# Loading the attention input and the residual input at the start of each batch iteration

## The chip, the cores and the metric

The kernel runs on one core of a Trainium2 chip. The metric is the device time of one execution in microseconds (us); lower is better. A core has TensorE (PE, matrix products and transposes), VectorE (DVE), ScalarE (ACT), GpSimd (POOL) and SyncE (SP). In this kernel nearly all transfers between device memory and the on-chip buffer are issued by SP, in the order of its program, into one queue that 16 DMA engines serve.

## The reference

Two layers are applied to x of shape (8, 512, 256), with a condition vector of 64 values for each of the 8 batches. Cut to what matters:

```python
# layer 0, for each batch: attention with 16 heads of 16, then SwiGLU
x = x + a_alpha * attention(gamma * rmsnorm(x) + beta)
x = x + f_alpha * (silu(h @ gate.T) * (h @ hidden.T) @ out.T + out_b)   # h: the second adaptive norm of x
# layer 1
u = (x * scale * rsqrt(mean(x * x) + eps)) @ up.T
h = val * gelu(gate)                  # the two halves of u
y = act_quant(h) @ weight_quant(down).T
return y + x
```

The input x is read twice in layer 0: by the first norm, and by the first residual.

## The kernel before

Layer 0 is a software pipeline over the 8 batches, in iterations i = -1 to 8. Iteration i works on three batches at once: it prepares batch i + 1 (first norm, transposes, q, k and v, which go to device memory and come back stacked), runs the attention of batch i, and finishes batch i - 1 (output projection, first residual, second norm, SwiGLU, second residual). Each iteration has 32 steps z. A table of due times (T_SQ1, T_XN1, T_OT and so on) tells at which step of the three iterations of its life a batch has a piece of work done; every engine walks through the same steps, and semaphores tie the engines together. After it, layer 1 runs as a second pipeline over tiles of 128 rows, which the change does not touch.

The order of the transfers is written by hand, in SP's `iteration`. Two buffers hold the input x of one batch each, 512 KB:

- `xa` feeds the first norm. At step 1 of iteration i, ACT squares xa of batch i + 1 (L558). POOL turns the sums into rstd (L464, L466), DVE scales xa into xn (L714), and PE transposes xn (L1010). On DVE the low part of the attention output of batch i - 1 (L772) stands between the scaling and what follows, and PE waits for it ahead of the same transposes.
- `xr` feeds the first residual of batch i - 1 (L783), at steps 5 and 6 of iteration i, together with `al`, the rows of alpha (L383).

Before the change, `load_xr(i)` and `load_xa(i + 2)` stand in the middle of iteration i. The first waits until the first residual of batch i - 1 has used the buffer, some six steps into the iteration; xr is then read one iteration later. `load_xa(i + 2)` follows it and is read at the start of the next iteration.

Around them SP has, in this order: at the end of an iteration `stack(nxt, 1)`, twelve copies of 128 KB that bring q and k of half the heads from device memory (L329); at the start of the next, the save of x2 (L367), the load of `al` (L383), the load of half of v (L336), and `shift(i, 1)`, a store of 12 KB to device memory (L343) and, when that has landed, a load of 12 KB (L346). PE's scores of the second group of four heads (L1043, step 5) wait for that load. After them come xr and xa, and then the stores of q and k parts of the next batch (L351), which wait for POOL.

Of the kernel before, what the change touches and what calls it, by code (L numbers as in the profile page):

```python
# [31 lines left out]
def build(nc, x, cond, w, out):  # L32

    B, S, D = x.shape
# [7 lines left out]
    TT = S // P  # L42
# [44 lines left out]
    with ExitStack() as ctx:  # L87
        def sb(name, shape, dt=F32):
            return ctx.enter_context(nc.sbuf_tensor(name, shape, dt))
# [4 lines left out]
        def sem(name):  # L94
            return ctx.enter_context(nc.semaphore(name))
# [31 lines left out]
        xa = sb("xa", [P, TT, D])  # L127
        xr = sb("xr", [P, TT, D])
# [91 lines left out]
        s = {n: sem(n) for n in names}  # L220

        def need(eng, name, per, b, k):


            v = b * per + k
            if isinstance(v, int) and (v <= 0 or b >= B):
                return
            eng.wait_ge(s[name], v)
# [5 lines left out]
        def past(eng, b):  # L234


            if not isinstance(b, int):
                eng.sem_inc(s["past"], 1)
# [54 lines left out]
        def rows_of(t, b):  # L293
            return t[bass.ds(b, 1), :, :].rearrange("o (t p) d -> p (o t) d", p=P)
# [3 lines left out]
        def _(sp):  # L298
            def need_sp(name, per, b, k):
                need(sp, name, per, b, k)  # L300
                past(sp, b)
# [13 lines left out]
            def stack(b, tile):  # L315

                for n in range(2):
                    need_sp(f"parts{n}_st", 16 * KD, b, 16 * (tile + 1))

                need_sp("st_mm", 2 * STEPS, b - 1, HT * 4 * (tile + 1))  # L320
                pieces = ((0, HT, f"stack{tile}_ld"),)
                if b == 0 and tile == 0:

                    sp.wait_ge(s["qkv_t"], len(WG_QKV))
                    pieces = ((0, GROUP, "stack_first"), (GROUP, HT, "stack0_ld"))
                for h0, h1, name in pieces:
                    for st, which, parts in ((qst, 0, Q_PARTS), (kst, 1, K_PARTS)):
                        for g, part in enumerate(parts):
                            sp.dma_start(st[g * DH:(g + 1) * DH, tile * HT + h0:tile * HT + h1, :],  # L329
                                         parts_d[bass.ds(b, 1), which, part, tile * P + h0 * DH:tile * P + h1 * DH, :].rearrange("o (h d) t -> d (o h) t", d=DH)).then_inc(s[name], 16)  # L330

            def v_load(b, tile):
                need_sp("v_st", 16, b, 16)
                need_sp("pv_mm", NG * KT, b - 1, NG * KT // 2 * (tile + 1))
                h0 = tile * HT
                sp.dma_start(vst[:, :, h0:h0 + HT, :],  # L336
                             v_d[bass.ds(b, 1), :, :, h0:h0 + HT, :].rearrange("o p t h w -> p (o t) (h w)")).then_inc(s[f"v{tile}_ld"], 16)

            def shift(b, g):

                n0, n1 = g * GROUP * TT, (g + 1) * GROUP * TT
                need_sp("shift_c", 4 * NG, b, 4 * (g + 1))
                sp.dma_start(shift_d[bass.ds(b, 1), :, n0:n1, :].rearrange("o n m t -> m (o n) t"), shift3[:, :, :]).then_inc(s["shift_st"], 16)  # L343
                need_sp("shift_st", 16 * (H // GROUP), b, 16 * (g + 1))
                need_sp("st_mm", 2 * STEPS, b - 1, 4 * GROUP * (g + 1))
                sp.dma_start(qst[KROWS:KROWS + NPART, g * GROUP:(g + 1) * GROUP, :],  # L346
                             shift_d[bass.ds(b, 1), :, n0:n1, :].rearrange("o n (h j) t -> (o n) h (j t)", h=GROUP)).then_inc(s["shift_ld"], 16)

            def store_parts(b, j):
                need_sp("qk_l", 2 * KD, b, j + 1)  # L350
                sp.dma_start(parts_d[bass.ds(b, 1), j % 2, :, (j // 2) * P:(j // 2 + 1) * P, :].rearrange("o n p t -> p (o n) t"),  # L351
                             qk3[:, j % 2, :, :]).then_inc(s[f"parts{j % 2}_st"], 16)

            def load_xa(b):
                need_sp("sq1", TT, b, 0)
                need_sp("xn1", TT, b, 0)
                sp.dma_start(xa[:, :, :], rows_of(x, b)).then_inc(s["xa_load"], 16)

            def load_xr(b):
                need_sp("x1_", 2, b, 0)  # L360
                if b == 0:
                    sp.wait_ge(s["row_ob"], 1)
                sp.dma_start(xr[:, :, :], rows_of(x, b)).then_inc(s["xr_load"], 16)

            def store_x2(b):
                need_sp("x2_", 2, b, 2)
                sp.dma_start(rows_of(x2_d, b), x1[:, :, :]).then_inc(s["x2_st"], 16)  # L367

            def iteration(i, prev, here, prep):
                last, nxt = i - 1, i + 1  # L370
                if not here and prev:

                    sp.wait_ge(s["st_mm"], 2 * STEPS * B)
                    sp.dma_start(raw_down.rearrange("p (r i) -> p r i", i=F), w["down_w"].rearrange("(r p) i -> p r i", p=P)).then_inc(s["raw_down_load"], 16)
                    sp.dma_start(raw_up, w["up_w"].rearrange("(r p) i -> p r i", p=P)).then_inc(s["raw_up_load"], 16)
                if not isinstance(i, int) or i >= 2:
                    store_x2(i - 2)
                if prev:
                    need_sp("yt", 2, last, 0)
                    need_sp("x1b", 1, last, 0)  # L380
                    if last == 0:
                        sp.wait_ge(s["alpha_stored"], 16)
                    sp.dma_start(al[:, :], alpha_d[bass.ds(last, 1), :].broadcast_to([P, 3 * D])).then_inc(s["al_load"], 16)  # L383
                if here:
                    v_load(i, 1)
                    shift(i, 1)
                    load_xr(i)
                if i + 2 < B:
                    load_xa(i + 2)
                if prep:  # L390
                    store_parts(nxt, 0)
                    store_parts(nxt, 1)
                if i == -1:
                    stack(0, 0)
                if here:
                    shift(i, 2)
                if prep:
                    store_parts(nxt, 2)
                    store_parts(nxt, 3)
                    if i != -1:  # L400
                        stack(nxt, 0)
                    need_sp("v_h", TT // 2, nxt, TT // 2)
                    sp.dma_start(v_d[bass.ds(nxt, 1), :, :, :, :].rearrange("o p t h w -> p (o t h w)"), v3[:, :, :, :]).then_inc(s["v_st"], 16)
                    if i == -1:

                        sp.wait_ge(s["cw2_t"], 1)
                        sp.wait_ge(s["wt_t"], 1)
                    v_load(nxt, 0)
                if i == -1:
                    sp.wait_ge(s["row_ob"], 1)  # L410
                    sp.dma_start(alpha_d, arow[:, :]).then_inc(s["alpha_stored"], 16)
                if here:
                    shift(i, 3)
                if prep:
                    shift(nxt, 0)
                    stack(nxt, 1)
                if prev and not here:
                    store_x2(last)

            run_pipeline(sp, iteration)  # L420


# [864 lines left out]
```

## Time and profile before

Three runs: 1182.79, 1184.68 and 1187.3 us; the median is 1184.68 us.

| | |
|---|---|
| profiled execution | 1187.3 us |
| its span | 1185.5 us |
| SP: longest waits in all | L343 on DVE 233.2 us, L436 on DVE 197.8, L351 on POOL 121.1, L367 on DVE 92.8, L363 on DVE 88.0 |
| DVE | 810.4 us busy, 68% |
| ACT | 558.2 us busy, 47% |
| POOL | 300.8 us busy, 25% |
| chain that ended last | PE 76%, DVE 13%, issue 4%, the rest 2% or less each |
| DMA | 92.69 MB, mean 78 GB/s |
| mean granted TensorE clock | 0.953 of full |

How to read it: the busy share of an engine is its time with an instruction running over the span. The chain that ended last is followed back from the last instruction, at each step to what released it. A wait of SP costs time only where something behind it in SP's order is wanted. The kernel has one iteration of layer 0 every 102 us or so once the pipeline is full, from about 260 us to 860 us; layer 1 fills the time after 930 us.

### The profile page before, as it was taken

To read this page: it belongs to the slowest core of one execution; us is meant where nothing else is said; L and a number is where in the kernel's file an instruction comes from. 1 tells how busy PE (TensorE), PEld (TensorE's weight loads), DVE (VectorE), ACT (ScalarE), POOL (GpSimd) and SP (SyncE) were. 2 spreads that over 40 slices of the span, in tenths; PEclk is the share of its full clock that TensorE was granted. 3 is DMA by queue.
4 is the path that set the end of the run, shared out by engine and by line. 5 is a ranking of instruction groups with operands and counts; after the bars stand their busy time and mean duration, and the time that the engine had idled before them with its cause. 6 is when DMAs were issued, how large, how long until landed. Compare 5 with 4: busy or idle time off the path is not lost.

```text
span 1185.5 us, 19054 instructions
## 1 busy us (share of the span) xinstructions
PE 1059.5 (89%) x6775; PEld 733.0 (62%) x6775; DVE 810.4 (68%) x1616; ACT 558.2 (47%) x1242; POOL 300.8 (25%) x372
## 2 busy tenths in 40 slices
PE   5788689998998999999899899979958799999997
PEld 4424146764674675567467557735848677777775
DVE  2776577578568756956876785676353568888886
ACT  2356357456556746655664574555512422222221
POOL 2311013212321321322132132202203323333331
PEclk8879789999999999999999999999978899999998
DMA  6464255352605525270561516140040101111211
GB/s 218 135 109 96 67 86 127 71 103 65 134 2 104 132 66 104 64 135 16 101 134 54 105 59 122 27 96 2 1 138 1 54 27 55 54 54 54 63 54 36
DMA packets 87949, 92.69 MB, mean 78 GB/s; under 512 B 10432, under 2 KB 85192, under 8 KB 86832
## 3 DMA queue, kind: packets, MB, share of 16 engines
q1 hardware_dynamic: 87040, 90.70, 33.6%
q8 instruction: 54, 0.88, 0.3%
q10 hardware_dynamic: 816, 0.79, 0.2%
q14 instruction: 39, 0.32, 0.1%
HBM read 61.68 MB, written 29.78 MB: 77 GB/s over the span
## 4 chain that ended last, share of the span: by engine, by line
PE 76%; DVE 13%; issue 4%; POOL 2%; DMA 2%; ACT 2%; SPq 1%; POOLq 0%; DVEq 0%; ACTq 0%
PE gen L952 29%; PE core L952 14%; PE pvb L1055 10%; PE core L1029 8%; PE core L1043 7%; DVE negmax L738 6%; PE gen L1244 2%; DVE xn L714 1%; PE pvb L1237 1%; ACT xn L558 1%; PE gen L1010 1%; DMA v_d<-v 1%; POOL stat L466 1%; PE gen L1093 1%; PE gen L975 1%
## 5 line engine op out<-in xcount | busy, mean ns | idle before, releaser
L738 DVE TENSOR_REDUCE negmax<-core 128x1 f32<-128x512 f32 x512 | 338.0, 686 | 187.3 <-PE core L1029 186.2
L570 ACT ACTIVATE p<-core 128x512 f32<-128x512 f32 x512 | 278.3, 597 | 160.2 <-PE core L1043 157.6
L1029 PE MATMUL core<-kst,qst 96*128 96x512 bf16 x512 | 196.3, 400 | 47.1 <-DVE negmax L738 28.7
L952 PE MATMUL gen<-hs,wgh 128*128 128x256 f32 x1536 | 220.7, 295 | 9.1 <-DVE a L792 5.8
L952 PEld LDWEIGHTS gen<-hs,wgh 128*128 128x128 f32 x1536 | 198.0, 191 | 27.8 <-DVE a L792 9.0
L952 PE MATMUL core<-wgh,hs 128*128 128x512 f32 x768 | 194.6, 403 | 1.8 <-POOL hs L525 1.8
L486 POOL TENSOR_TENSOR a<-a 128x256 fp32r<-128x256 f32 x128 | 93.9, 734 | 331.2 <-ACT a L588 331.2
L1043 PE MATMUL core<-qst,kst 99*128 99x512 bf16 x512 | 159.5, 392 | 2.6 <-DMA qst<-shift_d 2.6
L952 PEld LDWEIGHTS core<-wgh,hs 128*128 128x128 f32 x768 | 141.4, 191 | 30.5 <-POOL hs L525 2.2
L1029 PEld LDWEIGHTS core<-kst,qst 96*128 96x128 bf16 x512 | 46.6, 97 | 168.1 <-DVE negmax L738 80.6
L1055 PE MATMUL pvb<-p,vst 128*32 128x512 f32 x1024 | 127.3, 616 | 0.0
L952 PE MATMUL gen<-wout,a 128*128 128x256 f32 x768 | 113.0, 284 | 1.1 <-POOL a L486 1.1
L588 ACT CAST a<-a 128x256 fp32r<-128x256 f32 x128 | 52.1, 407 | 111.9 <-DVE a L792 86.0
L952 PEld LDWEIGHTS gen<-wout,a 128*128 128x128 f32 x768 | 100.1, 189 | 3.5 <-ACT a L588 1.3
L665 ACT CAST hs<-h 128x256 fp32r<-128x256 f32 x32 | 13.0, 407 | 154.6 <-DVE h L891 154.6
L788 DVE SCALAR_TENSOR_TENSOR ug<-th,gen 128x256 f32<-128x256 f32 x128 | 52.9, 413 | 40.3 <-ACT th L583 40.3
L1043 PEld LDWEIGHTS core<-qst,kst 99*128 99x128 bf16 x512 | 50.5, 100 | 36.6 <-ACT p L570 5.3
L897 DVE TENSOR_TENSOR qst<-core,p 128x512 f32<-128x512 f32 x64 | 44.2, 692 | 40.6 <-PE core L952 23.3
L531 POOL TENSOR_SCALAR kst<-qst 128x1024 bf16<-128x1024 f32 x32 | 33.5, 1046 | 143.8 <-DVE qst L911 143.8
L1055 PEld LDWEIGHTS pvb<-p,vst 128*32 128x32 f32 x1024 | 27.2, 111 | 67.6 <-issue 65.5
L583 ACT ACTIVATE th<-gen 128x256 f32<-128x256 f32 x128 | 49.0, 383 | 41.6 <-PE gen L952 39.2
L952 PE MATMUL gen<-hp,wqkv 128*128 128x512 f32 x192 | 57.1, 436 | 5.9 <-POOL hp L471 4.5
(149 smaller groups left out, 1221.8 us busy)
## 6 DMA issues: line engine op xcount, KB each, us to landing
parts_d<-qk SPq DMA_DIRECT2D x32, 384.0 KB, 2.6
qst<-parts_d SPq DMA_DIRECT2D x90, 128.0 KB, 4.7
kst<-parts_d SPq DMA_DIRECT2D x90, 128.0 KB, 7.9
v_d<-v SPq DMA_DIRECT2D x8, 1024.0 KB, 10.8
vst<-v_d SPq DMA_DIRECT2D x16, 512.0 KB, 5.1
xa<-in_x_dram SPq DMA_DIRECT2D x8, 512.0 KB, 5.4
xr<-in_x_dram SPq DMA_DIRECT2D x8, 512.0 KB, 4.1
x_d<-x SPq DMA_DIRECT2D x8, 512.0 KB, 5.7
```

The lines of the kernel that those rows point to most:

```text
L486: pool.tensor_tensor(a2[1][:, n % 2, :], a32[:, n % 2, :], a2[0][:, n % 2, :].bitcast(F32), ALU.subtract).then_inc(s["a_lo"], 1)
L531: pool.tensor_scalar(qi[t % 2], q32[t % 2], -ROUND, 1.0, ALU.add, ALU.mult).then_inc(s["qi_"], 1)
L570: act.activation(p32[:, ring(b, m), k * S:(k + 1) * S], stb[k], ACT.Exp, scale=SCALE).then_inc(s["exp_"], 1)
L583: act.activation(th[:, n % 2, :], gen[n % 2][:, 0:HALF], ACT.Tanh, scale=0.5).then_inc(s["tanh_"], 1)
L588: act.copy(a2[0][:, n % 2, :], a32[:, n % 2, :]).then_inc(s["ah"], 1)
L738: dve.tensor_reduce(negmax[:, n // TT, n % TT:n % TT + 1], smb[n % 2], AX_X, ALU.max, negate=True).then_inc(s["smax"], 1)
L788: dve.scalar_tensor_tensor(out=ug[:, n % 2, :], in0=th[:, n % 2, :], scalar=1.0, in1=gen[n % 2][:, 0:HALF], op0=ALU.add, op1=ALU.mult).the ...
L897: dve.tensor_tensor(hb[t % 2][:, c * S:(c + 1) * S], stb[c], ge[:, c, 0:S], ALU.mult).then_inc(s["hmul"], 1)
L952: last = pe.matmul(out_, l, r, start=start and i == 0, stop=stop and i == len(passes) - 1, **kw)
L1029: pe.matmul(smb[n % 2], qst[0:KROWS, h, q * P:(q + 1) * P], kst[0:KROWS, h, :], start=True, stop=True).then_inc(s["smax_mm"], 1)
L1043: last = pe.matmul(stb[k], kst[0:KROWS + NPART, h, kt * P:(kt + 1) * P], qst[0:KROWS + NPART, h, :], start=True, stop=True)
L1055: last = pe.matmul(pvb[j * VW:(j + 1) * VW, :], vst[:, kt, GROUP * g + j, :], p32[:, ring(b, m - 1 + j // 2), (j % 2) * S:(j % 2 + 1) * S] ...
```

## The change

The two helper functions are gone and their loads are written into SP's `iteration` at other places. xa of batch i + 1 is now loaded at the start of iteration i, ahead of the save of x2. (Batch 0 has its own load ahead of the pipeline, as before.) xr of batch i - 1 is loaded behind the save of x2, ahead of al. The same transfers with the same sizes are made, and no other engine has a different program.

```diff
@@ -351,17 +351,6 @@
                 sp.dma_start(parts_d[bass.ds(b, 1), j % 2, :, (j // 2) * P:(j // 2 + 1) * P, :].rearrange("o n p t -> p (o n) t"),
                              qk3[:, j % 2, :, :]).then_inc(s[f"parts{j % 2}_st"], 16)
 
-            def load_xa(b):
-                need_sp("sq1", TT, b, 0)
-                need_sp("xn1", TT, b, 0)
-                sp.dma_start(xa[:, :, :], rows_of(x, b)).then_inc(s["xa_load"], 16)
-
-            def load_xr(b):
-                need_sp("x1_", 2, b, 0)
-                if b == 0:
-                    sp.wait_ge(s["row_ob"], 1)
-                sp.dma_start(xr[:, :, :], rows_of(x, b)).then_inc(s["xr_load"], 16)
-
             def store_x2(b):
                 need_sp("x2_", 2, b, 2)
                 sp.dma_start(rows_of(x2_d, b), x1[:, :, :]).then_inc(s["x2_st"], 16)
@@ -373,9 +362,17 @@
                     sp.wait_ge(s["st_mm"], 2 * STEPS * B)
                     sp.dma_start(raw_down.rearrange("p (r i) -> p r i", i=F), w["down_w"].rearrange("(r p) i -> p r i", p=P)).then_inc(s["raw_down_load"], 16)
                     sp.dma_start(raw_up, w["up_w"].rearrange("(r p) i -> p r i", p=P)).then_inc(s["raw_up_load"], 16)
+                if prep and here:
+                    need_sp("sq1", TT, nxt, 0)
+                    need_sp("xn1", TT, nxt, 0)
+                    sp.dma_start(xa[:, :, :], rows_of(x, nxt)).then_inc(s["xa_load"], 16)
                 if not isinstance(i, int) or i >= 2:
                     store_x2(i - 2)
                 if prev:
+                    need_sp("x1_", 2, last, 0)
+                    if last == 0:
+                        sp.wait_ge(s["row_ob"], 1)
+                    sp.dma_start(xr[:, :, :], rows_of(x, last)).then_inc(s["xr_load"], 16)
                     need_sp("yt", 2, last, 0)
                     need_sp("x1b", 1, last, 0)
                     if last == 0:
@@ -384,9 +381,6 @@
                 if here:
                     v_load(i, 1)
                     shift(i, 1)
-                    load_xr(i)
-                if i + 2 < B:
-                    load_xa(i + 2)
                 if prep:
                     store_parts(nxt, 0)
                     store_parts(nxt, 1)
```

SP's order from the end of an iteration of the steady loop to the middle of the next, before. x_d is the device copy of x2, parts_d that of the q and k parts, and an x6 row is six copies:

```order
L329 DMA qst<-parts_d 16x8x512 x6
L329 DMA kst<-parts_d 16x8x512 x6
L367 DMA x_d<-x 128x4x256
L383 DMA al<-alpha_d 128x768
L336 DMA vst<-v_d 128x4x256
L343 DMA shift_d<-shift 16x3x128
L346 DMA qst<-shift_d 3x2048
L363 DMA xr<-in_x_dram 128x4x256
L357 DMA xa<-in_x_dram 128x4x256
L351 DMA parts_d<-qk 128x3x512 x2
```

The same place of the changed kernel:

```order
L329 DMA qst<-parts_d 16x8x512 x6
L329 DMA kst<-parts_d 16x8x512 x6
L368 DMA xa<-in_x_dram 128x4x256
L356 DMA x_d<-x 128x4x256
L375 DMA xr<-in_x_dram 128x4x256
L380 DMA al<-alpha_d 128x768
L336 DMA vst<-v_d 128x4x256
L343 DMA shift_d<-shift 16x3x128
L346 DMA qst<-shift_d 3x2048
L351 DMA parts_d<-qk 128x3x512 x2
```

xa and xr, which stood behind the two shift transfers, now stand ahead of them and of al and vst; xa comes directly behind the twelve copies of the stack. The xa of the first list is that of the batch after the next, the xa of the second that of the next batch.

## Rows read from the trace of the kernel before

**Rows 1.** The page: busy time and share of the span, by engine.
```profile
PE 1059.5 (89%) x6775; PEld 733.0 (62%) x6775; DVE 810.4 (68%) x1616; ACT 558.2 (47%) x1242; POOL 300.8 (25%) x372
```

**Rows 2.** Timeline of SP's queue, start of iteration 5: start us, us, engine, line.
```profile
562.61 2.80 SPq L329 DMA_DIRECT2D kst<-parts_d  x6
568.79 0.38 SPq L367 DMA_DIRECT2D x_d<-x  x1
...
574.56 0.31 SPq L343 DMA_DIRECT2D shift_d<-shift  x1
...
577.67 0.26 SPq L346 DMA_DIRECT2D qst<-shift_d  x1
589.93 0.40 SPq L363 DMA_DIRECT2D xr<-in_x_dram  x1
...
596.73 3.09 SPq L351 DMA_DIRECT2D parts_d<-qk  x2
```

**Rows 3.** The same stretch, timeline of ACT, POOL, DVE and PE.
```profile
572.86 0.42 ACT L558 ACTIVATE xn<-xa 128x256 f32<-128x256 f32 x1
...
574.92 1.02 POOL L466 TENSOR_TENSOR stat<-stat,half_pow 128x4 f32<-128x4 f32 x1
...
577.27 1.14 DVE L714 TENSOR_SCALAR xn<-xa,stat 128x256 f32<-128x256 f32 x4
...
579.26 1.06 PE L1010 MATMUL gen<-ident,xn 128*128 128x128 f32 x8 [1.48 <-DVE hs L772]
...
582.78 0.60 PE L1043 MATMUL core<-qst,kst 99*128 99x512 bf16 x2
```

**Rows 4.** DMA issues, five windows: tile, KB each, median us to landing.
```profile
vst<-v_d SPq DMA_DIRECT2D x1, 512.0 KB, 9.6
...
al<-alpha_d SPq DMA_DIRECT2D x1, 384.0 KB, 10.0
...
x_d<-x SPq DMA_DIRECT2D x1, 512.0 KB, 4.6
...
x_d<-x SPq DMA_DIRECT2D x1, 512.0 KB, 6.3
...
xr<-in_x_dram SPq DMA_DIRECT2D x1, 512.0 KB, 4.0
```

**Rows 5.** Timeline of SP, ACT and DVE, start of iterations 0, 1 and 2.
```profile
67.62 0.53 SPq L336 DMA_DIRECT2D vst<-v_d  x1
...
73.39 0.42 ACT L558 ACTIVATE xn<-xa 128x256 f32<-128x256 f32 x1
...
78.01 1.13 DVE L714 TENSOR_SCALAR xn<-xa,stat 128x256 f32<-128x256 f32 x4
...
153.65 0.43 SPq L383 DMA_DIRECT2D al<-alpha_d  x1
...
157.43 0.42 ACT L558 ACTIVATE xn<-xa 128x256 f32<-128x256 f32 x1
...
164.44 1.14 DVE L714 TENSOR_SCALAR xn<-xa,stat 128x256 f32<-128x256 f32 x4
...
259.84 0.38 SPq L367 DMA_DIRECT2D x_d<-x  x1
...
264.04 0.42 ACT L558 ACTIVATE xn<-xa 128x256 f32<-128x256 f32 x1
...
269.92 1.13 DVE L714 TENSOR_SCALAR xn<-xa,stat 128x256 f32<-128x256 f32 x4
```

**Rows 6.** Windows: us, five engines' busy us, PEclk, DMA share, GB/s.
```profile
574.00:576.00 2.00, 2.00 (x18) 0.37 (x10) 0.50 (x3) 2.00 (x8) 1.21 (x2) 1.00 1.06 397
...
164.00:170.00 6.00, 5.52 (x18) 3.11 (x19) 4.70 (x12) 1.97 (x4) 0.00 (x0) 0.50 0.08 19
```

**Rows 7.** Timeline of PE in iteration 1, of DVE in iteration 8.
```profile
166.28 1.94 PE L1010 MATMUL gen<-ident,xn 128*128 128x128 f32 x8 [0.48 <-DVE hs L772]
...
882.65 0.69 DVE L732 TENSOR_TENSOR th<-gen,al 128x512 f32<-128x512 f32 x1 [1.54 <-PE gen L952]
```

## The prediction, made before the changed kernel was run

> **What bounds the kernel now.** I read the shares on the page first, then SP's queue in order of time, then ACT, POOL, DVE and PE in the same microseconds, and last the DMA issues of single windows. PE is busy 89% of the span [rows 1], so a delay of PE in the attention loop is seldom made up. The change touches two loads, and the question is when each is issued, when it lands, and who reads it.
>
> Iteration 5 stands for the steady loop. SP issues the six kst copies of stack(6, 1) at 562.61 for 2.80 us, so it is free at 565.4; it then waits for the DVE and issues the save of x2 at 568.79 [rows 2]. ACT squares xa from 572.86; it found xa in place, since SP had loaded it most of an iteration earlier. POOL's power ends at 574.92 + 1.02 = 575.94, so squares to rstd take 3.08 us. DVE scales xa at 577.27, then computes the low part of the attention output (hs), and PE, which had idled 1.48 us for exactly that, transposes xn at 579.26 [rows 3]. The reader should see that DVE starts its scaling 1.33 us after rstd is there. Less about 0.05 us for the handover, 1.28 us is all the slack that a late xa has. Past it, each us goes through DVE to a PE that is already waiting.
>
> **What is removed.** SP sat at L363 until 589.93, and xa followed it [rows 2]. SP's next work is the store of parts at 596.73, which waits for POOL's qk parts and not for these loads: it comes 6.8 us after SP was free. Neither the freed wait nor the freed bytes pay anybody. I cost it at nothing. The start-up load of xa for batch 1 goes too; it stood last in its queue, again with no follower: nothing.
>
> **What is moved: xa.** It now goes out at the start of the iteration that squares it, right behind the twelve copies of stack. SP reaches it in time (565.4), but the queue does not. What the row for the x2 save shows is the landing of the first 512 KB behind those copies: issued at 568.79, landed 6.3 us later [rows 2, 4], at 575.09, although a lone 512 KB load lands in 4.0 us [rows 4]. The bytes before it set this, not its own issue, so xa, in the same place of the queue, lands at 575.1 too. ACT wants it at 572.86: late by 2.23 us, less 1.28 us slack, so 0.95 us per iteration.
>
> The same working at the other starts [rows 4, 5], with chain 3.08 + 0.05 = 3.13 us:
> - Iteration 0: the first 512 KB behind the stack (vst) lands at 67.62 + 9.6 = 77.22, ACT wants xa at 73.39: late 3.83. DVE starts at 78.01, so slack is 78.01 - 73.39 - 3.13 = 1.49. Cost 2.34 us.
> - Iteration 1: al, 384 KB, lands at 153.65 + 10.0 = 163.65. 128 KB more at 397 GB/s [rows 6] is 0.33, so 163.98 against 157.43: late 6.55. Slack 164.44 - 157.43 - 3.13 = 3.88. Cost 2.67 us.
> - Iteration 2: 259.84 + 4.6 = 264.44 against 264.04: late 0.40. Slack 269.92 - 264.04 - 3.13 = 2.75. Cost 0.
> - Iterations 3 and 4 lie between 2 and 5; I take a third and two thirds of 0.95: 0.3 and 0.6. Iteration 6 I take as 5. Iteration 7 prepares nothing.
>
> Sum: 2.34 + 2.67 + 0 + 0.3 + 0.6 + 0.95 + 0.95 = 7.8 us. Bounds: if xa could land as a lone load does, 565.4 + 4.0 = 569.4, it would be early and cost 0; if none of the lateness met slack, iterations 0, 1, 2 and 5 alone would cost 3.83 + 6.55 + 0.40 + 2.23 = 13.0 us, and the other three at most 2.23 each, 19.7 in all. I take 7.8, since the slack is read from the same rows.
>
> While ACT waits for xa, the two exps of the next step stand behind the squares on ACT, and the scores that reuse their PSUM banks on PE behind them. The exps would leave ACT about as late as xa's lateness less the idle time ACT had; this path and the one through DVE run side by side and meet at the same transposes of PE, so I do not add it. Were it the longer one, it would cost at most the lateness itself, which is the bound above.
>
> **What is moved: xr.** It is wanted at DVE's first residual only, after the scores at 582.78, and it is through the queue before the shift transfers that I turn to now. No cost of its own. Its other effect is on shift(i, 1), whose two small transfers, issued at 574.56 and 577.67, come behind it in the queue. Before PE's scores of the second head group at 582.78 [rows 2, 3] they must both be over. 1 MB at 397 GB/s [rows 6] is 2.6 us more in the queue, so the second goes out at 580.3. With the 0.95 us that PE loses anyway the scores are due at 583.7, and 3.4 us remain. The first of the pair took 577.67 - 574.56 = 3.1 us in a full queue [rows 2], so I cost it at nothing, with 0.3 us to spare. The bounds are 0 and, if the second landed 2 us late in six iterations, 12 us. In iteration 8 xr goes behind 3 MB of raw weights, as al did before; DVE's first residual there followed an idle of 1.54 us that PE ended, not a DMA [rows 7]. No cost.
>
> **The sum.** The profiled execution took 1187.3 us for a span of 1185.5. Plus 7.8 this is 1195.1 us. That execution is the slowest of the three shown and lies 2.6 us over their median, 1184.68; on the median the forecast is 1192.5 us.
>
> **Rivals.**
> - *xa is in time* (not slower). If the late loads of iterations 3 to 6 come 1 us sooner than the x2 row says, the 1.28 us of slack covers most of it and only iterations 0 and 1 pay, 5.0 us: 1189.7. If PE makes those up too, 1184.7. It decides where the landing is less than 1.28 us after ACT's want. For it: a mere 0.95 us is at stake in each late iteration, and in iteration 2 it is hidden already. Against: the four rows of a first transfer behind the stack, of three tiles, have it land 4.6 to 10.0 us after issue [rows 4]. The Trainium skill (DMA: Bandwidth & Descriptors, section Queues, rings and completion order) says that each DMA engine takes descriptors in ring order; by that rule xa cannot overtake the stack copies, and this rival keeps only the slack.
> - *PE's clock falls more often.* In iteration 1 the granted clock was 0.50 from 164 to 170 [rows 6], the 1.2 GHz level, and the eight transposes took 1.94 us there against 1.06 [rows 3, 7]. PE was busy 5.5 us of these six; at 1.94/1.06 = 1.83 that is 3.0 us of work at full clock, so one such stretch costs 2.5 us. In iteration 5 it was 1.00 [rows 6], and the transposes behind the idle of 1.48 us ran at 1.06 us [rows 3], so it held over that idle, which now becomes 2.4. If it falls in two to five more iterations, 5 to 12.5 us are added: 1197.5 to 1205. The Trainium skill (TensorE: Matmul & The Clock Gate, Part 1) says the throttled state is the default and only activity lifts it; by that rule longer waits of PE speak for this rival.
> - *The shift load becomes the wait.* The 0.3 us margin fails by 2 us in six iterations: 1192.5 + 12 = 1204.5. For it: the queue holds 2.4 MB behind the stack instead of 1.4. Against: in most iterations the second transfer is not so near its use.
> - *Faster.* As PE's waits move, half-clock stretches such as that of iteration 1 fall elsewhere or go. If it and two like it went, and xa came in time, 7.5 us would be saved: 1177.2. Nothing but chance speaks for it.
>
> **How the numbers follow.** Chances: forecast 0.50 (own range 1189.5 to 1196), xa in time 0.27, more low clock 0.12, shift load 0.07, faster 0.04. About 0.5% (5.9 us) is what a measurement of this kernel can tell from no change; the borders are 1178.8 and 1190.6. Slower by more: 0.43 of the forecast's 0.50, plus 0.12 and 0.07, 0.62. Within: 0.07 and 0.27, 0.34. Faster 0.04. The range that holds 8 in 10 leaves out the fully hidden end below and the far ends of the two costly rivals: 1186.5 to 1201.
>
> **What would show it.** Right: SP issues xa near 565 of iteration 5 and ACT idles before its squares on the DMA of xa, about 2 us there, 4 in iteration 0, 6.5 in iteration 1, next to nothing in iteration 2; PE's idle before the transposes of xn grows from 1.48 to about 2.4; shift's second transfer starts near 580 with no PE wait on it; DVE's residual never waits for xr. Wrong: no ACT wait on xa, or landings well before 575; a wait of the L1043 scores on shift_d; or a fallen clock in later iterations.

## The result, and the profile after

The changed kernel took 1205.45 us (median of 4 runs, 1201.4 to 1206.28) against 1185.91 us for the kernel before: a ratio of 1.0153, 95% interval 1.0118 to 1.0188, or 19.5 us more. The forecast was slower, at 1192.5 us, with a range that ended at 1201. The direction was right; the size was short by 13 us, and the time lies outside the range.

The profiled execution took 1211.01 us for a span of 1209.2, so it is 5.6 us above the median. The page of the kernel after, the shares of the engines and the chain that ended last:

```profile
PE 1073.2 (89%) x6775; PEld 740.7 (61%) x6775; DVE 813.5 (67%) x1616; ACT 558.0 (46%) x1242; POOL 300.3 (25%) x372
...
PE 70%; DVE 10%; DMA 7%; issue 4%; SPq 3%; POOL 3%; ACT 2%; POOLq 0%; ACTq 0%; DVEq 0%
PE gen L946 27%; PE core L946 14%; PE pvb L1049 8%; PE core L1023 7%; PE core L1037 6%; DMA xa<-in_x_dram 6%; DVE negmax L732 4%; SPq L329 3%; PE gen L1238 2%; ACT xn L552 2%; DVE xn L708 1%; PE gen L1004 1%; POOL stat L460 1%; PE pvb L1231 1%; DMA v_d<-v 1%
```

PE is at 89% as before [rows 1], but 13.7 us busier with the same instructions. The chain, 76% PE and 2% DMA before, now holds 7% of DMA, and 6% is the load of xa alone. (Line numbers of the kernel after are lower by six: L552 is the squares, L1004 the transposes of xn, L1037 the scores, L766 the low part hs, L460 POOL's power.)

SP's queue at the start of iteration 5, in the kernel after:

```profile
583.74 2.80 SPq L329 DMA_DIRECT2D kst<-parts_d  x6
...
586.63 0.39 SPq L368 DMA_DIRECT2D xa<-in_x_dram  x1
...
589.92 0.38 SPq L356 DMA_DIRECT2D x_d<-x  x1
...
596.88 0.32 SPq L343 DMA_DIRECT2D shift_d<-shift  x1
...
602.32 0.26 SPq L346 DMA_DIRECT2D qst<-shift_d  x1
...
619.45 3.09 SPq L351 DMA_DIRECT2D parts_d<-qk  x2
```

This answers [rows 2]. xa goes out 0.1 us behind the last stack copy, as forecast. The store of parts, freed of the wait at L363, goes out 35.7 us after the start of the kst copies (619.45 - 583.74), where it was 34.1 us in the kernel before [rows 2]: nothing was gained there.

ACT, DVE and PE in the same stretch, and below them the same four lines one iteration later, with PE's scores of step 3 between:

```profile
596.54 0.42 ACT L552 ACTIVATE xn<-xa 128x256 f32<-128x256 f32 x1 [2.44 <-DMA xa<-in_x_dram]
...
599.99 1.13 DVE L708 TENSOR_SCALAR xn<-xa,stat 128x256 f32<-128x256 f32 x4
...
601.98 1.07 PE L1004 MATMUL gen<-ident,xn 128*128 128x128 f32 x8 [1.48 <-DVE hs L766]
...
700.61 0.42 ACT L552 ACTIVATE xn<-xa 128x256 f32<-128x256 f32 x1 [2.59 <-DMA xa<-in_x_dram]
...
702.84 0.87 PE L1037 MATMUL core<-qst,kst 99*128 99x512 bf16 x2 [0.67 <-ACT p L564]
...
703.72 1.14 DVE L708 TENSOR_SCALAR xn<-xa,stat 128x256 f32<-128x256 f32 x4 [1.31 <-POOL stat L460]
...
705.72 1.94 PE L1004 MATMUL gen<-ident,xn 128*128 128x128 f32 x8 [1.79 <-DVE hs L766]
...
710.73 0.60 PE L1037 MATMUL core<-qst,kst 99*128 99x512 bf16 x2
```

Set beside [rows 3], ACT now idles 2.44 and 2.59 us for the DMA of xa. In iteration 5 the transposes of xn take 1.07 us, at full clock, behind the same idle of 1.48 us as before. In iteration 6 they take 1.94, and PE has idled twice before them: 0.67 us on ACT's late exps and 1.79 us on hs. The windows of that place show the clock (PE, PEld, DVE, ACT and POOL busy, PEclk, DMA share, GB/s):

```profile
703.00:705.00 2.00, 0.84 (x3) 0.11 (x2) 1.28 (x5) 2.00 (x5) 0.69 (x1) 1.00 1.05 366
...
705.00:707.00 2.00, 1.28 (x6) 1.31 (x7) 2.00 (x4) 0.22 (x1) 0.00 (x0) 0.65 0.19 52
707.00:709.00 2.00, 2.00 (x9) 1.11 (x7) 0.95 (x2) 0.45 (x1) 0.00 (x0) 0.50 0.02 6
```

PE was busy 0.84 of 2 us at the full 2.4 GHz; then the granted clock fell to 0.50, the 1.2 GHz level, just as the work came. The kernel before had 1.00 at this place in all of iterations 3 to 6. Iteration 5 of the kernel after has a stretch of lower clock too, but at another place:

```profile
592.00:594.00 2.00, 1.63 (x7) 1.01 (x8) 1.74 (x4) 1.26 (x3) 0.00 (x0) 0.74 1.13 127
594.00:596.00 2.00, 2.00 (x10) 1.45 (x8) 0.74 (x2) 0.10 (x1) 0.00 (x0) 0.50 1.07 269
```

It begins at 593.0, before ACT starts to idle on xa at 594.1, and behind two idles of PE (0.79 and 0.78 us) that the kernel before has as well. The late xa of that iteration did not cause it. PE itself is later by it, which may be why its idle on hs stays at 1.48 us there. Over iterations 2 to 6, kernel before and kernel after:

```profile
253.66:767.57 513.91, 479.08 (x3301) 323.93 (x3300) 368.90 (x741) 299.61 (x660) 132.86 (x145) 1.00 0.42 87
```

```profile
262.31:793.23 530.92, 490.98 (x3301) 332.38 (x3300) 371.47 (x741) 299.23 (x660) 132.66 (x145) 0.97 0.42 85
```

The spans are cut at the start of the kst copies of SP. The same PE instructions (x3301) are 11.9 us busier, at a mean clock of 0.97 instead of 1.00.

The distances between those cuts give the loss by iteration (us; the row of iteration i holds its start; "half" is the time in which the trace's PEclk stood at the lower level):

| iteration | before | half | after | half | after, second profile | xa behind xr | 20 fillers |
|---|---|---|---|---|---|---|---|
| 0 | 86.0 | 23.8 | 92.2 | 36.9 | 92.4 | 92.9 | 88.0 |
| 1 | 102.9 | 6.8 | 105.6 | 10.2 | 105.8 | 107.7 | 103.0 |
| 2 | 104.4 | 3.4 | 109.4 | 10.2 | 109.1 | 109.1 | 104.9 |
| 3 | 102.1 | 0 | 105.4 | 6.8 | 105.4 | 108.4 | 103.5 |
| 4 | 102.5 | 0 | 106.7 | 6.8 | 106.1 | 107.7 | 103.5 |
| 5 | 102.5 | 0 | 103.9 | 3.4 | 104.1 | 108.8 | 105.6 |
| 6 | 102.5 | 0 | 105.6 | 3.4 | 105.4 | 108.1 | 103.9 |

### The profile page after: what moved, and what is told of

Read it like the earlier page. It is cut to its first block, busy times and chain, and to the rows that moved or that the text cites. A ratio compares the mean times of both kernels' runs of the same rounds, so it can differ in the third digit from the quotient of the medians.

```text
span 1209.2 us, 19054 instructions
## 1 busy us (share of the span) xinstructions
PE 1073.2 (89%) x6775; PEld 740.7 (61%) x6775; DVE 813.5 (67%) x1616; ACT 558.0 (46%) x1242; POOL 300.3 (25%) x372
## 4 chain that ended last, share of the span: by engine, by line
PE 70%; DVE 10%; DMA 7%; issue 4%; SPq 3%; POOL 3%; ACT 2%; POOLq 0%; ACTq 0%; DVEq 0%
PE gen L946 27%; PE core L946 14%; PE pvb L1049 8%; PE core L1023 7%; PE core L1037 6%; DMA xa<-in_x_dram 6%; DVE negmax L732 4%; SPq L329 3%; PE gen L1238 2%; ACT xn L552 2%; DVE xn L708 1%; PE gen L1004 1%; POOL stat L460 1%; PE pvb L1231 1%; DMA v_d<-v 1%
## 5 line engine op out<-in xcount | busy, mean ns | idle before, releaser
L1023 PE MATMUL core<-kst,qst 96*128 96x512 bf16 x512 | 198.9, 406 | 47.9 <-DVE negmax L732 30.0
L480 POOL TENSOR_TENSOR a<-a 128x256 fp32r<-128x256 f32 x128 | 93.7, 732 | 333.7 <-ACT a L582 333.7
L1037 PE MATMUL core<-qst,kst 99*128 99x512 bf16 x512 | 164.5, 401 | 10.3 <-ACT p L564 7.4
L1037 PEld LDWEIGHTS core<-qst,kst 99*128 99x128 bf16 x512 | 51.3, 102 | 49.0 <-ACT p L564 17.5
## 6 DMA issues: line engine op xcount, KB each, us to landing
xa<-in_x_dram SPq DMA_DIRECT2D x8, 512.0 KB, 10.1
```

What stands on the lines that cost most here:

```text
L480: pool.tensor_tensor(a2[1][:, n % 2, :], a32[:, n % 2, :], a2[0][:, n % 2, :].bitcast(F32), ALU.subtract).then_inc(s["a_lo"], 1)
L1023: pe.matmul(smb[n % 2], qst[0:KROWS, h, q * P:(q + 1) * P], kst[0:KROWS, h, :], start=True, stop=True).then_inc(s["smax_mm"], 1)
L1037: last = pe.matmul(stb[k], kst[0:KROWS + NPART, h, kt * P:(kt + 1) * P], qst[0:KROWS + NPART, h, :], start=True, stop=True)
```

## The experiments

Ratios are to the kernel before, run in turn on the same chip, with their 95% intervals. Fillers are transposes of the constant `ident` on PE into a bank that the next real transposes overwrite. The diffs are shortened to the lines that matter; where xa is issued at another place, its load ahead of `store_x2` is gone.

**Which of the two loads.** First xa alone was moved, then xr alone.

```diff
 # xa only: the kernel after, with xr put back
-                    sp.dma_start(xr[:, :, :], rows_of(x, last))     # behind store_x2
+                    sp.dma_start(xr[:, :, :], rows_of(x, i))        # behind shift(i, 1), as before
```

> Only xa is moved (loaded directly behind the stack copies); xr stays where it was. Theory 1 (the late xa is the whole cause, through ACT's squares and the clock that PE loses while it waits): the same loss as with both moved, ratio to the kernel before 1.012 to 1.018, 1200 to 1207 us. Rival (xr and the traffic it puts ahead of al, v and the two shift transfers carries half of it): 1.005 to 1.010.

```diff
 # xr only: the kernel after, with xa put back
-                    sp.dma_start(xa[:, :, :], rows_of(x, nxt))      # ahead of store_x2
+                    sp.dma_start(xa[:, :, :], rows_of(x, i + 2))    # behind shift(i, 1)
```

> Only xr is moved (ahead of al); xa is loaded an iteration early as before. Theory 1: no change, ratio 0.998 to 1.003, 1183 to 1189 us. Rival (xr carries half): 1.005 to 1.010, with PE waiting on the shift load or DVE on xr.

Measured: xa only 1205.16 us, 1.0166 (1.0100 to 1.0233), as much as with both. xr only 1187.06 us, 1.0018 (0.9981 to 1.0055), no change. xa carries the loss, xr none that can be seen.

**The place in the queue.** The same xa load went ahead of the twelve stack copies.

```diff
                     shift(nxt, 0)
+                    if i + 2 < B:
+                        need_sp("sq1", TT, i + 2, 0)
+                        need_sp("xn1", TT, i + 2, 0)
+                        sp.dma_start(xa[:, :, :], rows_of(x, i + 2)).then_inc(s["xa_load"], 16)
                     stack(nxt, 1)
```

> As the changed kernel, but xa is issued just ahead of the twelve stack copies instead of just behind them, one batch further ahead in the program and about 6 us earlier in the queue. Theory 1 (the place in the queue makes xa late, not its size): ACT no longer idles on xa, ratio 0.998 to 1.004; the stack lands 1.3 us later, which only iteration 1 pays. Rival (the loss comes from xr, or from any loads bunched at the start of the iteration): 1.008 to 1.018.

Measured: 1188.65 us, 1.0014 (0.9982 to 1.0045). Twelve issues earlier, the loss is gone within the noise, though not every wait: in iteration 0 the stack copies now take 15.9 us from the first issue to the last landing (13.8 before), and PE idles 2.38 us until they are there. The waits of ACT for xa, of the kernel after and of this one:

```profile
ACT xn L552 <- DMA xa<-in_x_dram: 28.5, 8, 5.4
```

```profile
ACT xn L552 <- DMA xa<-in_x_dram: 5.7, 1, 5.7
```

The columns are us in all, times, and the longest. The single wait that is left is the first load of the kernel, which was there before the change.

**Another queue.** xa was issued by ACT, at its step 30, instead of SP.

```diff
+                    if z == STEPS - 2 and i + 2 < B:
+                        need(act, "sq1", TT, i + 2, 0)
+                        need(act, "xn1", TT, i + 2, 0)
+                        act.dma_start(xa[:, :, :], rows_of(x, i + 2)).then_inc(s["xa_load"], 16)
```

> The changed kernel, with xa issued at about the same moment (step 30 of the iteration before) from ACT's queue instead of SP's. Theory 3a (what makes xa late is the order within SP's queue, since the stack copies stand before it): in a queue of its own it shares the DMA engines with the stack and lands 4 to 7 us after issue instead of 10, before ACT wants it: ratio 0.999 to 1.004. Rival 3b (the DMA engines are full with the stack copies, whatever the queue): it still lands 9 to 10 us after issue, ratio 1.010 to 1.017.

Measured: 1196.95 us, 1.0082 (1.0056 to 1.0108), between the two. The issue of xa in iteration 6, in the window of its issue at 677.09 us (KB, us to landing):

```profile
xa<-in_x_dram ACTq DMA_DIRECT2D x1, 512.0 KB, 10.5
```

It left 1.5 us before SP was done issuing the stack copies, and still took 10.5 us; six of its seven loads took 9.8 to 12.1 us, and one, in iteration 1, 6.9. The order did change: here xa landed 1.4 us before the last stack copy (687.55 against 688.96), in the kernel after 1.4 us behind it (700.58 against 699.18). But the copies themselves then took 16.0 us from first issue to last landing instead of 14.2. So the theory of order within one queue falls: a 512 KB load in a queue of its own, beside the stack copies, mostly lands no sooner after its issue. ACT idles 1.50 us in this iteration instead of 2.59. Half of the loss came back, most likely by the issue that is 1.6 us earlier; this was not tried apart.

**Later still.** xa went behind the save of x2 and xr.

```diff
                 if prev:
                     ...
                     sp.dma_start(xr[:, :, :], rows_of(x, last)).then_inc(s["xr_load"], 16)
+                if prep and here:
+                    sp.dma_start(xa[:, :, :], rows_of(x, nxt)).then_inc(s["xa_load"], 16)
```

> The changed kernel with xa issued behind the save of x2 and xr, so that it lands one more 512 KB (iteration 1) or two (iterations 2 to 6) later: 1.3 us and five times 2.7 us, 14.8 us in all. Theory (each us past the slack reaches PE one for one): 1217 to 1223 us, ratio 1.026 to 1.032, ACT's idle on xa about 5.3 us in iterations 2 to 6. Rival (the lateness is partly taken up behind PE's wait, and what costs is the clock, lost once per start however long the wait): 1206 to 1213 us.

Measured: 1225.65 us, 1.0308 (1.0253 to 1.0362), 20 us over the kernel after. I had estimated 14.8 us of added lateness, and ACT's waits for xa grew from 28.5 to 43.0 us, so by 14.5:

```profile
ACT xn L553 <- DMA xa<-in_x_dram: 43.0, 8, 8.5
```

That is at least one for one; the rest goes with more lower clock (96 us between 60 and 800 us of the trace, 82 in the kernel after). The rival (a flat price per start) falls.

**ACT's order.** ACT squares xa behind the exps of the next step.

```diff
-                    for b in at(z, T_SQ1):          # ACT, behind the exps of step 1
+                    for b in at(z, T_SQ1 + 1):      # ACT, behind the exps of step 2, ahead of o_high
                         need(act, "xa_load", 16, b, 16)
                         squares(b, 1, xa)
```

> The changed kernel, but ACT squares xa behind the two exps of the next step instead of ahead of them, so a late xa no longer holds up the exps; the squares still start when xa lands. Theory 2a (the exps and the path over DVE are late side by side and only the longer counts, as the prediction took it): 1201 to 1207 us, though PE's wait of 7.4 us on exps is gone. Rival 2b (the two add up on PE): 4 to 7 us less, 1197 to 1201 us.

Measured: 1207.9 us, 1.0141 (1.0087 to 1.0195), like the kernel after. PE's waits for the pair of engines, in this kernel:

```profile
PE gen L1009 <- DVE hs L771: 15.7, 6, 4.1
```

and in the kernel after:

```profile
PE gen L1004 <- DVE hs L766: 9.8, 6, 1.8
...
PE core L1037 <- ACT p L564: 7.4, 6, 2.1
```

The wait on exps, 7.4 us, is gone and that on hs grew from 9.8 to 15.7 (that on xn, which holds iteration 0, from 7.8 to 10.4): the two paths end at one point of PE and are not to be added. The prediction had that right.

**The clock.** If PE's clock falls because PE idles, work without a purpose in that idle should hold it.

```diff
                         need(pe, "yt", 2, b - 3, 2)
+                        if 0 <= i < B:
+                            for t in range(12):
+                                pe.transpose(gen[XT_BANK[0]][:, ...], ident[:, :], ident[:, :])
                         need(pe, "ol", KD, b - 2, 1)
                         norm_t(b, 1)
```

> The changed kernel with 12 transposes of a constant on PE, written to the bank that the xn transposes overwrite, placed just ahead of PE's wait for them in iterations 0 to 6: about 1.6 us of work in an idle of 1.8 us. Theory 1a (more than half of the loss is TensorE's clock, which falls to 0.50 when PE idles there): the half-clock stretches at the starts of iterations 2 to 6 shrink or go, 1193 to 1200 us. Rival 1b (the loss is the lateness itself, the clock is little): 1203 to 1208 us.

> Control for the filler: the kernel before with the same 12 transposes of a constant at the same place, 1.5 us of work in PE's idle of 1.48 us there. If the filler only acts by holding the clock, it gives nothing here, where no half-clock stretch stands at the starts of iterations 3 to 6, and costs at most 0.3 us in each of 7 iterations: ratio 0.998 to 1.003. If it helped by something else than the clock (warm operands, order), it would gain here too: 0.990 to 0.997.

Measured: in the changed kernel 1200.24 us, 1.0117 (1.0068 to 1.0167), at the edge of what the clock theory gave, and with an interval that overlaps that of the changed kernel; this run alone decides nothing. In the kernel before 1184.36 us, 0.9961 (0.9934 to 0.9988): I had expected the control to be neutral, and it is not. Its result lies in the range that I had given to a filler that helps by something else than the clock. Its trace shows one place where the clock is better. In iteration 1 it is back sooner than before, and the transposes of xn, 1.94 us in [rows 7], run in 1.04, right behind fillers which start at the lower clock:

```profile
163.81 2.17 PE L1183 MATMUL gen<-ident 128*128 128x128 f32 x12
165.81 1.04 PE L1010 MATMUL gen<-ident,xn 128*128 128x128 f32 x8
```

Iterations 2 to 6 of the control take 514.0 us, as before (513.9). But iteration 1 is only 0.3 us shorter and iteration 0 1.5 us, and the two profiled executions are 1.9 us apart, where the ratio stands for 4.6 us. Where most of the control's gain comes from, and whether it is the clock, is not shown.

Then 8 more fillers went ahead of the scores of step 3, where PE waits for the late exps.

```diff
+                        if z == 3 and 0 <= i and i + 1 < B:
+                            for t in range(8):
+                                pe.transpose(gen[XT_BANK[0]][:, ...], ident[:, :], ident[:, :])
                         scores(b, m)
```

> The changed kernel with the 12 filler transposes and 8 more (1 us) ahead of PE's scores of step 3, where it waits for ACT's late exps. If what is left of the loss is still clock: 1195 to 1199 us, with next to no half-clock stretch at the starts of iterations 2 to 6. If what is left is lateness alone, 1.5 us and more in each of seven iterations: 1199 to 1203 us, no better than with 12.

Measured: 1193.86 us, 1.0083 (1.0050 to 1.0117), below both of my ranges and nearer to that of the clock. In iterations 2 to 6 PE has 100 matrix instructions more than the kernel after, takes 521.3 us instead of 530.9, and has its clock back:

```profile
255.66:776.97 521.31, 492.03 (x3401) 337.13 (x3400) 369.37 (x741) 299.70 (x660) 132.77 (x145) 0.99 0.41 86
```

PE's idle ahead of the xn transposes was nearly filled (0.5 us in all on hs, after 9.8), so the fillers cost next to nothing there, and what stays is the late xa: 521.3 - 513.9 = 7.4 us over the kernel before, where the kernel after has 17.0. In the table above iterations 3 and 4, which have no lower clock in either kernel, take 1.4 and 1.0 us more than before.

The last step put xa in time in that same kernel, ahead of the stack.

> The kernel with 20 filler transposes, and xa issued just ahead of the stack copies instead of just behind them; nothing else differs from the run with 20 fillers (ratio 1.0083). If the rest of the loss there is the late xa and no longer the clock, it goes entirely: ratio 0.994 to 0.999, like the kernel before with 12 fillers. If some of the rest has another cause (the fillers' own time on PE, or xr and the bunched loads), 1.002 to 1.006 remains.

Measured: 1192.27 us, 1.0033 (1.0007 to 1.0060). 0.5% went with the late xa and 0.33% stayed. Against the run with xa ahead of the stack and no filler (1.0014) the 20 fillers bring nothing: where xa is in time there is no gain to be had from them. They no longer lie in idle time either. PE in iteration 6:

```profile
689.23 0.39 PE L1023 MATMUL core<-kst,qst 96*128 96x512 bf16 x1 [0.57 <-DVE negmax L732]
689.46 1.04 PE L1156 MATMUL gen<-ident 128*128 128x128 f32 x8
...
690.99 1.47 PE L1182 MATMUL gen<-ident 128*128 128x128 f32 x12
692.30 1.04 PE L1004 MATMUL gen<-ident,xn 128*128 128x128 f32 x8
```

From the scores maximum of step 3 to the transposes of xn PE takes 692.30 - 689.23 = 3.07 us, with no idle. In the kernel before it was 2.53 us:

```profile
679.19 0.39 PE L1029 MATMUL core<-kst,qst 96*128 96x512 bf16 x1 [0.57 <-DVE negmax L738]
...
681.72 1.06 PE L1010 MATMUL gen<-ident,xn 128*128 128x128 f32 x8 [1.48 <-DVE hs L772]
```

That is 0.54 us more; in each of 7 iterations it would be 3.8 us or 0.32%, just what remained. But the trace does not bear it out as the cause. Iterations 2 to 6 take 516.1 us, 2.2 over the kernel before, and iterations 2 to 5 are 1.0 us shorter than there. Iteration 0 is the long one, 93.7 us after 86.0 (in an execution 5.5 us over the median). PE idles there until just after the stack copies, which xa now precedes, have landed at 80.72 (the row names no releaser, but the copies are what its next scores read):

```profile
80.81 0.59 PE L1023 MATMUL core<-kst,qst 96*128 96x512 bf16 x2 [4.05 <-issue]
```

So of my alternatives the late xa was one part of the rest, and something else the other: the fillers' own time, this wait for the stack, or both. Which, is not shown.

**A version that beats both.** The kernel before with the 12 fillers, and 36 and 18 more in PE's two long waits for stack copies in iterations 0 and 1.

> The kernel before with the 12 filler transposes of the control, and with 36 and 18 more in the two long waits of PE for stack copies (5.4 us in iteration 0 at batch 1's first scores, 2.5 us at the start of iteration 1). Clock theory: the half-clock stretches of 13.6 us near 122 and 6.8 us near 163 shrink or go, 3 to 7 us less than before, ratio 0.993 to 0.997. Rival (a filler in those waits changes nothing, since the granted clock follows something else, or PE was not the limit there): the control's 0.996 at best, to 1.000.

Measured: 1181.23 us, 0.9962 (0.9936 to 0.9988), the gain of the 12 alone. The fillers did their work at 122 us, but another wait of PE, for shift's load, came right behind:

```profile
117.94 4.15 PE L1023 MATMUL core<-ident 128*128 128x128 f32 x36
...
129.48 1.03 PE L1047 MATMUL core<-qst,kst 99*128 99x512 bf16 x2 [3.58 <-DMA qst<-shift_d]
```

At 3.58 us it is longer than in the kernel before (2.6), and the clock fell there instead. The best version found is 0.4% faster than the kernel before, with the 12 fillers of each iteration alone or with the 54 more.

**The changed kernel again.**

> The changed kernel once more, for a second profile: its times agree with the first set (ratio 1.013 to 1.018); ACT idles 2.3 to 2.9 us on xa in each of iterations 2 to 6; half-clock stretches stand behind the xn transposes of at least three of these five, not always the same ones. If the clock had nothing to do with the late xa they would be as rare there as in the kernel before, none in iterations 3 to 6.

Measured: 1206.02 us, 1.0168 (1.0108 to 1.0227). Its profile shows the lower clock in iterations 0 to 6 to the same microseconds as the first (82 us between 60 and 800 us of the trace in each, 42 in the kernel before), and differs in where the transposes of xn are slow: 1.94 us now in iteration 5 too (1.07 in the first), and 1.84 in iteration 6. ACT's idle on xa was 1.40 us in iteration 5 and 2.04 to 2.83 in the others of 2 to 6, in four of the five below the 2.3 to 2.9 that I had written. In iteration 5 PE had not idled on exps, only 1.71 us on hs:

```profile
601.67 1.94 PE L1004 MATMUL gen<-ident,xn 128*128 128x128 f32 x8 [1.71 <-DVE hs L766]
```

## Why the prediction fell short, point by point

- *Direction, and the way the lateness takes: right.* xa alone is late, it reaches PE through ACT, POOL and DVE, and the freed wait of SP pays nobody.
- *The landing of xa: right in the steady loop, wrong at iterations 2 to 4.* The page of the kernel after has a median of 10.1 us from issue to landing:

```profile
xa<-in_x_dram SPq DMA_DIRECT2D x8, 512.0 KB, 10.1
```

  In iteration 5 that gave a lateness of 2.44 us where the forecast had 2.23, in iterations 0 and 1 4.28 and 5.43 (3.83 and 6.55 forecast). In iteration 2 it was 2.75, and 0.40 was forecast. There I had taken the landing of the x2 save from one execution in which the stack copies went faster than in iteration 5. The windows of the kernel before at both:

```profile
258.00:260.00 2.00, 1.69 (x12) 0.97 (x10) 1.94 (x4) 1.09 (x2) 0.00 (x0) 1.00 1.12 145
...
568.00:570.00 2.00, 1.21 (x8) 0.57 (x6) 1.97 (x5) 0.88 (x2) 0.00 (x0) 1.00 1.14 126
```

  and of the kernel after in iteration 2:

```profile
266.00:268.00 2.00, 2.00 (x14) 1.50 (x14) 1.61 (x3) 1.09 (x3) 0.00 (x0) 1.00 1.13 123
```

  The stack copies went at 145 GB/s there and at about 126 elsewhere. With xr only, the same stretch had 142 GB/s, with xa ahead of the stack 125: it varies between executions and not with the change. My interpolation for iterations 3 and 4 rested on that value too. A lateness of 2.7 to 3.0 us in iterations 2 to 4 leaves 1.4 to 1.7 us past a slack of 1.28, where I had 0, 0.3 and 0.6.
- *The cost of lateness in the steady loop: the term was too small.* From the transposes of o to those of xn PE took 8.55 us in iteration 6 and 7.15 before (starts 697.17 and 705.72 against 674.57 and 681.72), 1.40 us where 0.95 was forecast, since xa was 0.36 us later than I had it. With the lateness as measured and my own slacks the sum is 2.8 us for iteration 0, 1.6 for iteration 1 and 7.0 for iterations 2 to 6, so 11.4 instead of 7.8. PE's idle ahead of the xn transposes, for which I had said 2.4 us in iteration 5, stayed 1.48 there and was 1.78 to 1.79 in iterations 2, 3, 4 and 6, with 0.67 to 1.06 us more on the exps.
- *The step that failed: the clock.* The forecast let PE's longer idle cost its own length only. It gave the case in which the clock falls in two to five more iterations a chance of 0.12 and a time of 1197.5 to 1205. That is the case that came, at its upper end: in iterations 0 to 6 the lower clock stands for 77.7 us instead of 34.0. It is there in every iteration from 2 to 6 (in iteration 5 at a place that the late xa does not explain), and 13 us more of it in iteration 0 (36.9 against 23.8). I had argued from a clock that held over an idle of 1.48 us, and put the longer idles at no cost in clock. In iterations 2, 3, 4 and 6 the transposes behind them ran at 0.50. The Trainium skill (TensorE: Matmul & The Clock Gate, Part 1) says that "the default state is throttled, and activity releases the throttle"; the runs with fillers, which are nothing but activity, agree: with 12 of them in the changed kernel the eight transposes took 1.1 us in iterations 2 to 6 instead of 1.94.
- *How it divides.* The whole is 1.5 to 1.7% in three sets of runs. With 20 fillers covering PE's idle, 0.83% is left: lateness of about 0.8%, near 10 us, against 7.8 forecast. The other 0.7 to 0.85%, 8 to 10 us, goes away with the fillers, and in iterations 2 to 6 it goes together with the lower clock (mean 0.99 instead of 0.97, 9.6 us less). That is the clock's share, against nothing forecast. One doubt stays: 12 fillers gained 0.4% in the kernel before too, and if they bring that for a reason of their own, the clock's share in the change is smaller by as much. Against this stands that 20 fillers gained nothing where xa was ahead of the stack. The intervals are 0.3% and more on each side, so the halves are not sharper than some 4 us.
- *xr, the shift load and the closing block: right.* xr alone changed nothing; PE's wait on shift_d stayed one wait, 2.4 us after 2.6 before.
- *xa behind the stack: right in place, not the whole reason.* In SP's queue xa did land behind the stack copies, by 1.2 to 1.5 us, as the prediction had it. In ACT's queue it landed ahead of the last of them, and yet mostly no sooner after its issue: the order within one queue was not what decided. The Trainium skill (DMA: Bandwidth & Descriptors, section Issuing engines are not separate DMA queues) says that DMAs of different engines "will ultimately run on the same 16 DMA engines and interleave with each other"; the 10.5 us of that run agree.

## What to carry to other kernels

A prefetch that looks needlessly early may be what keeps a load out of a burst: before moving it towards its use, read how long the first transfer behind that burst takes to land, in several executions or iterations, and take the slow ones. Where PE already idles near its use, price any further idle twice, once at its length and once at the clock that it can lose on the work behind it. A few dummy transposes in such a gap help to tell the two prices apart, if the same fillers also go into the kernel whose load is in time: here they were not neutral there.

## What the runs showed of the hardware

- The xn transposes ran at the lower clock behind PE idles of 0.67 + 1.79 us, but also behind a single one of 1.71 (the changed kernel again, iteration 5), and in part behind one of 1.48 (xa only, iteration 6: 1.34 us). They ran at full clock behind one of 1.48 in iterations 2 to 6 of the kernel before, and once behind one of 1.78 (xa only, iteration 2: 1.06 us). So the length of the last idle alone does not decide. With 12 transposes of a constant in that gap (1.5 us) the eight xn transposes behind it ran in about 1.1 us in iterations 2 to 6, where they had mostly taken 1.94.
- A 512 KB load beside twelve copies of 128 KB took 10.0 us (median; 6.9 to 12.1) from ACT's queue, and behind them in SP's queue 10.1; alone it took 4.0 [rows 4], and issued ahead of the copies 3.9 (median).
- The stack copies moved 125 GB/s in some executions and 145 in others at the same place of the program, with the same instructions. What sets this stays open.
